# A cond-residual attention and GRU kernel: batch 1's rows kept in V's place during setup, V's first products behind the first scores, W_out's preparation spread over other engines

## The edit

Batch 1's x is loaded to the place of V's first half (`V[:, 0]`), ahead of W_q, with a semaphore of its own, and is squared, scaled and turned from there; `xb` is free for batch 2 after batch 0's transposes. On TensorE the transposes of batch 1's x and the turns of K and Q go ahead of `scores(0)`, all of V's products and the low part of Q's second product go behind it, and the 18 `warm` transposes go. The low parts of batch 1's x move from GpSimd to VectorE, and so do W_out's low parts, two of them in pass 1 and two in pass 2. VectorE's `high(0)` and `low(0)` come behind `keep_turned_p(3)`. ScalarE casts W_out in two halves, in passes 0 and 1, and W_q in two halves around `square_first(0)`. GpSimd adds the identity to W_out before its last reciprocal root of batch 0, once V's first copy is done.

```diff
             sem(n) for n in ("k_out", "k_blocks_in", "k_blocks_turned", "q_out", "q_blocks_in", "q_blocks_turned", "q_scaled"))
+        s_x1 = sem("second_x")
+        s_wl = sem("wo_low_parts")
         s_gd = [sem("first_gates0"), sem("first_gates1")]
...
             def load_x(b):
-                if b < 2:
-                    if b:
-                        sp.wait_ge(s_xT, 2 * b)
+                if b == 0:
                     sp.dma_start(xb, x[b].rearrange("(i p) d -> p i d", p=128)).then_inc(s_x, 16)
...
                 if b == 2:
-                    sp.wait_ge(s_xT, 4)
+                    sp.wait_ge(s_xT, 2)
                 else:
...
             load_w(1)
+
+            sp.dma_start(V[:, 0], x[1].rearrange("(i p) d -> p i d", p=128)).then_inc(s_x1, 16)
             load_w(0)
-            load_x(1)
             load_w(2)
...
                         c = 2 * half + k
-                        last = pe.transpose(v[:, k, 128 * i:128 * i + 128], xb[:, i, 128 * c:128 * c + 128], ident)
+                        rows = V[:, 0] if b == 1 else xb
+                        last = pe.transpose(v[:, k, 128 * i:128 * i + 128], rows[:, i, 128 * c:128 * c + 128], ident)
                 last.then_inc(s_xT, 1)
...
                 n = slice(g * D, (g + 1) * D)
-                pe.wait_ge(s_xlo, 2 * b + 1)
+                if b == 1:
+                    pe.wait_ge(s_xl0, 3)
+                else:
+                    pe.wait_ge(s_xlo, 2 * b - 1)
                 terms = [(c, xp, wp) for c in range(KC) for xp, wp in ((xh, wqh), (xl, wqh), (xh, wql))]
...
                 if (b, i) == (0, 0):
-                    pe.wait_ge(s_wi, 2 * KC)
+                    pe.wait_ge(s_wl, KC)
                 for c in range(KC):
...
+            bank_free(("rows", 1, 0))
+            x_transpose(1, 0, BANK["rows", 1, 0])
+            x_transpose(1, 1, 5)
             first_product(0, 0, 4, 0, 1, 2)
+            turn(0, 0, 1, 0)
             bank_free(("project", 0, 1, 0))
-            first_product(1, 0, BANK["project", 0, 1, 0], 0, 1, 2)
+            first_product(1, 0, BANK["project", 0, 1, 0], 0, 1)
+
+            pe.wait_ge(s_qk0[1], 1)
+            turn(0, 0, 0, 0)
+            turn(0, 1, 1, 1)
...
-            turn(0, 0, 1, 0)
-            passed(("rows", 1, 0))
-
-            pe.wait_ge(s_nrm, 1)
-            x_transpose(1, 1, 2)
+            scores(0)
+            first_product(1, 0, BANK["project", 0, 1, 0], 2)
+
             first_product(0, 2, 5, 0, 1)
-
-            pe.wait_ge(s_qk0[1], 1)
-            turn(0, 0, 0, 0)
-            turn(0, 1, 1, 1)
-            scores(0)
-
             first_product(1, 2, 4, 0, 1)
...
             first_product(1, 2, 4, 2)
-
-            emptied(pe, ("project", 0, 1, 0))
-            warm(18, 6)
             for p in range(NP):
...
                 v.wait_ge(s_rx, 2 * b + 2)
+                rows = V[:, 0] if b == 1 else xb
                 for i in range(2):
-                    v.tensor_scalar(xb[:, i, :], xb[:, i, :], rx[:, i:i + 1], None, ALU.mult).then_inc(s_xs, 1)
+                    v.tensor_scalar(rows[:, i, :], rows[:, i, :], rx[:, i:i + 1], None, ALU.mult).then_inc(s_xs, 1)
...
                 v.wait_ge(s_xt, b - 1)
-                v.wait_ge(s_xlo, 2 * b + half - 1)
+                v.wait_ge(s_xlo, 2 * b + half - 3)
                 for k in range(2):
...
-            def x_low(half):
+            def x_low(b, half):
                 h = slice(2 * half, 2 * half + 2)
-                v.wait_ge(s_xh0, 2 * half + 2)
-                v.tensor_tensor(xl[0][:, h, :], xf1 if half else xf, xh[0][:, h, :].bitcast(F32), ALU.subtract).then_inc(s_xl0, 1)
+                if b:
+                    v.wait_ge(s_xh, half + 1)
+                else:
+                    v.wait_ge(s_xh0, 4)
+                v.tensor_tensor(xl[b][:, h, :], (xf, xf1)[half], xh[b][:, h, :].bitcast(F32), ALU.subtract).then_inc(s_xl0, 1)
...
             def keep_first_v(i):
+
+                v.wait_ge(s_xT, 4)
                 v.wait_ge(s_qkv, 5 + i)
...
                                 oh[:, c:c + 2, q].bitcast(F32), ALU.subtract).then_inc(s_ol, 1)
+
+            def wo_low(c):
+                v.wait_ge(s_woh, c // 2 + 1)
+                v.tensor_tensor(wo_l[:, c, :], wout[:, c, :], wo_h[:, c, :].bitcast(F32), ALU.subtract).then_inc(s_wl, 1)
...
             first_affine(1, 1)
-            x_low(1)
+            x_low(0, 1)
             wq_low(1, 2)
             wq_low(1, 3)
-            wq_low(0, 0)
+            x_scale(1)
             squares(0, 0, 1)
...
             v.tensor_tensor(gqs, gqs, vT[:, 13:14], ALU.mult).then_inc(s_aff, 1)
-            for c in range(1, KC):
+            for c in range(3):
                 wq_low(0, c)
             squares(0, 1, 1)
-            x_scale(1)
+            wq_low(0, 3)
             normalize(0, 0, 1)
-            squares(0, 0, 0)
-            wq_low(2, 0)
-            wq_low(2, 1)
+            x_low(1, 0)
             keep_turned_k(0)
             normalize(0, 1, 1)
-            wq_low(2, 2)
+            squares(0, 0, 0)
             keep_turned_k(1)
-            wq_low(2, 3)
-            squares(0, 1, 0)
+            x_low(1, 1)
...
             maxima(0, 1)
+            for c in range(KC):
+                wq_low(2, c)
             keep_first_v(0)
             keep_first_v(1)
+            squares(0, 1, 0)
             recips(0)
...
                     normalize(n, 1, 1)
-                if p and n < NB:
+                if p > 1 and n < NB:
                     high(p - 1)
...
                 keep_turned_p(2 * p + 1)
-                if p == NP - 1:
+                if p in (1, NP - 1):
                     high(p - 1)
...
                     v.tensor_tensor(bias[:, 0:2 * D], bias[:, 0:2 * D], bhh[:, 0:2 * D], ALU.add).then_inc(s_bias, 1)
+                if b == 0 and w in (1, 2):
+                    wo_low(2 * w - 2)
+                    wo_low(2 * w - 1)
                 if b and w == 1:
...
             def square(b, i):
-                s.wait_ge(s_x, 16 * (b + 1))
+                if b == 1:
+                    s.wait_ge(s_x1, 16)
+                else:
+                    s.wait_ge(s_x, 16 * max(b, 1))
                 if b and i == 0:
...
                     s.wait_ge(s_ssx, 2 * b + i)
-                s.activation(xsq, xb[:, i, :], ACT.Square, accum_out=ssx[:, i:i + 1]).then_inc(s_ssx, 1)
+                s.activation(xsq, (V[:, 0] if b == 1 else xb)[:, i, :], ACT.Square, accum_out=ssx[:, i:i + 1]).then_inc(s_ssx, 1)
             def square_blocks(m):
-                s.wait_ge(s_x, 32 + 256 * (m - 1))
+                s.wait_ge(s_x, 16 + 256 * (m - 1))
                 if m == 2:
...
-            def wq_high(g):
+            def wq_high(g, *halves):
                 n = slice(g * D, (g + 1) * D)
                 s.wait_ge(s_lw[g], 16)
-                for c in (slice(0, 2), slice(2, 4)):
+                for k in halves:
+                    c = slice(2 * k, 2 * k + 2)
                     s.copy(wqh[:, c, n], wstage[:, c, n]).then_inc(s_ws, 1)
...
             s.copy(V[:, 1, 1, :], ps[:, 5, :]).then_inc(s_ca, 1)
-            wq_high(1)
+            wq_high(1, 0, 1)
             for c in range(KC):
                 first_x_high(c)
-            wq_high(0)
-            square_first(0)
             square(1, 0)
             square(1, 1)
+            wq_high(0, 0)
+            square_first(0)
+            wq_high(0, 1)
             square_first(1)
-            wq_high(2)
+            second_affine(0, BANK["rows", 1, 0])
+            second_affine(1, 5)
+            x_high(1, 0)
+            x_high(1, 1)
             square_first(2)
...
             s.copy(raw[:, 0, :], ps[:, 4, :]).then_inc(s_raw0, 1)
-            second_affine(0, BANK["rows", 1, 0])
-            second_affine(1, 2)
+            wq_high(2, 0, 1)
             s.wait_ge(s_qT, 2)
...
                          scale=gqs).then_inc(s_qk0[0], 1)
+            exps(0, 0)
             keep_raw(0, 1, 0)
+            exps(0, 1)
             square_raw(0, 1, 0)
-            x_high(1, 0)
-            x_high(1, 1)
-            exps(0, 0)
-            exps(0, 1)
             for p in range(NP):
...
                         x_high(m, 1)
-                if p == 0:
-                    s.wait_ge(s_wi, KC)
-                    s.copy(wo_h, wout).then_inc(s_woh, 1)
+                if p < 2:
+                    if p == 0:
+                        s.wait_ge(s_wi, KC)
+                    s.copy(wo_h[:, 2 * p:2 * p + 2, :], wout[:, 2 * p:2 * p + 2, :]).then_inc(s_woh, 1)
             keep_first_x1(F[2])
...
             rsqrt(0, 0, 0)
-            rsqrt(0, 1, 0)
-            x_low(1, 0)
-            x_low(1, 1)
+
+            g_.wait_ge(s_v, 1)
             g_.wait_ge(s_lwo, 16)
...
                 g_.tensor_tensor(w, w, ident, ALU.add).then_inc(s_wi, 1)
+            rsqrt(0, 1, 0)
...
                 rsqrt(n, 1, 1)
-                if b == 0:
-                    g_.wait_ge(s_woh, 1)
```

(2 more changed lines are left out.)

## What the kernel has to compute

```python
import jax, numpy as np

def _rms_norm(x, g):
    y = x * jax.lax.rsqrt(jnp.mean(x * x, axis=-1, keepdims=True) + 1e-6)
    return y * g

def attention(x, emb, W_emb, b_emb, g_norm, W_qkv, g_q, g_k, W_out):   # x (16, 256, 512), emb (16, 1, 512)
    scale, shift = jnp.split(emb @ W_emb + b_emb, 2, axis=-1)
    xn = _rms_norm(x, g_norm) * (1.0 + scale) + shift
    qkv = (xn @ W_qkv).reshape(b, n, 3, 16, 32)                          # 16 heads of 32
    q, k, v = (swapaxes(a, 1, 2) for a in moveaxis(qkv, 2, 0))
    q, k = _rms_norm(q, g_q), _rms_norm(k, g_k)
    attn = jax.nn.softmax(einsum('bhqd,bhkd->bhqk', q, k) * 32 ** -0.5, axis=-1)
    o = einsum('bhqk,bhkd->bhqd', attn, v) -> (b, n, 512)
    return o + o @ W_out

def gru(h, inputs, W_ih, W_hh, b_ih, b_hh):                             # 256 steps in order
    gi, gh = x_t @ W_ih + b_ih, h @ W_hh + b_hh
    r, z = sigmoid(i_r + h_r), sigmoid(i_z + h_z)
    n = tanh(i_n + r * h_n)
    h = (1.0 - z) * n + z * h

x = x + attention(x, cond[:, None, :], ...)
x = x + gru(cond, x, ...)                                               # all float32
```

## The kernel as it stood

| | before |
|---|---|
| median of 3 runs | 1703.67 us (1702.16 to 1703.89) |
| the profiled execution's own time | 1702.98 us |
| its span in the profile | 1701.2 us |
| granted TensorE clock, mean | 0.996 |
| busy: TensorE matmul, VectorE, ScalarE, GpSimd | 1666.0, 1170.8, 962.2, 426.9 us |
| TensorE busy in 0 to 80 us | 70.7 us |
| TensorE busy in 60 to 70 us | 6.54 us |

### Profiler output for the unedited kernel

How to read it: one execution, slowest core, us unless ns; L and a number is a source line. 1 busy time by engine, 2 the same in 40 slices (tenths; PEclk the granted TensorE clock), 3 DMA queues, 4 the chain that set the end, 5 groups by cost and what they waited for, 6 DMA issues and landing times.

```text
span 1701.2 us, 68277 instructions
## 1 busy us (share of the span) xinstructions
PE 1666.0 (98%) x28523; PEld 1224.8 (72%) x28523; DVE 1170.8 (69%) x4101; ACT 962.2 (57%) x3520; POOL 426.9 (25%) x484
## 2 busy tenths in 40 slices
PE   9899999999999998999999999999999999999996
PEld 6778887887878776666676666666666676666664
DVE  5888888888888875466666666666666666666665
ACT  5777777777777775244444444444444444444444
POOL 4544444444444432011111111111111111111111
PEclk9999999999999999999999999999999999999999
DMA  6144433333433326344433433433334334334331
GB/s 227 47 120 126 119 93 88 88 97 96 101 97 92 88 75 158 93 84 79 82 80 73 84 76 77 87 76 79 82 73 85 77 75 85 75 78 85 69 69 24
DMA packets 301963, 151.38 MB, mean 89 GB/s; under 512 B 142716, under 2 KB 281160, under 8 KB 301656
## 3 DMA queue, kind: packets, MB, share of 16 engines
q1 hardware_dynamic: 300272, 146.42, 38.7%
q10 hardware_dynamic: 1384, 0.60, 0.1%
HBM read 84.61 MB, written 62.13 MB: 86 GB/s over the span
## 4 chain that ended last, share of the span: by engine, by line
PE 92%; POOL 2%; issue 1%; SPq 1%; DVE 1%; DMA 1%; ACT 1%; POOLq 0%; DVEq 0%
PE ps L817 39%; PE ps L788 20%; PE ps L547 14%; PE ps L626 7%; PE ps L662 5%; PE ps L607 4%; PE ps L641 3%; POOL rq L1465 1%; PE ps L649 1%; DMA wstage<-in_L_cond_W_qkv_dram 1%; SPq L350 1%; PE ps L586 0%; POOL wo_l L1508 0%; DMA xscr<-x1s 0%; SPq L434 0%
## 5 line engine op out<-in xcount | busy, mean ns | idle before, releaser
L817 PE MATMUL ps<-whh,hT 128*32 128x192 f32 x16384 | 712.9, 326 | 11.8 <-DVE hT L1155 11.8
L817 PEld LDWEIGHTS ps<-whh,hT 128*32 128x32 f32 x16384 | 496.2, 110 | 209.9 <-DVE hT L1155 81.0
L1400 ACT ACTIVATE v<-ps 128x128 f32<-128x128 f32 x512 | 139.2, 272 | 433.9 <-PE ps L817 433.9
L788 PE MATMUL ps<-wih,x1T 128*32 128x256 f32 x6144 | 378.7, 381 | 0.7 <-ACT x1T L1297 0.7
L1534 POOL TENSOR_TENSOR outG<-hG,GI 128x128 f32<-128x128 f32 x256 | 117.6, 459 | 908.5 <-DVE hG L1148 908.5
L1129 DVE SCALAR_TENSOR_TENSOR v<-v,ps 128x64 f32<-128x64 f32 x512 | 113.3, 221 | 275.3 <-ACT v L1400 275.3
L788 PEld LDWEIGHTS ps<-wih,x1T 128*32 128x32 f32 x6144 | 199.7, 110 | 108.7 <-issue 2.7
L1278 ACT ACTIVATE P<-ps,nmx 128x256 f32<-128x256 f32 x496 | 229.7, 483 | 0.0
L1408 ACT ACTIVATE v<-v 128x64 f32<-128x64 f32 x512 | 131.1, 256 | 106.5 <-DVE v L1134 106.4
L1465 POOL TENSOR_TENSOR rq<-msq,mh 128x16 f32<-128x16 f32 x64 | 186.0, 2906 | 5.3
L919 DVE TENSOR_REDUCE nmx<-ps 128x4 f32<-128x1024 f32 x128 | 155.9, 1218 | 20.3 <-PE ps L607 20.0
(11 more groups left out here) (130 smaller groups left out, 1966.5 us busy)
## 6 DMA issues: line engine op xcount, KB each, us to landing
gscr<-nat SPq DMA_DIRECT2D x96, 256.0 KB, 2.9
GI<-gscr SPq DMA_DIRECT2D x124, 192.0 KB, 4.8
xres<-in_x_dram SPq DMA_DIRECT2D x32, 256.0 KB, 3.1
xscr<-x1s SPq DMA_DIRECT2D x32, 256.0 KB, 2.7
xblk<-x1s SPq DMA_DIRECT2D x128, 64.0 KB, 2.6
GI<-xscr SPq DMA_DIRECT2D x128, 64.0 KB, 2.5
out_dram<-outG SPq DMA_DIRECT2D x128, 64.0 KB, 2.2
x1n<-xblk SPq DMA_DIRECT2D x124, 64.0 KB, 2.4
```

The source lines that it names most:

```text
L788: last = pe.matmul(F[G % 2][q, n], x1T[:, tt % 2, j, c, :], wih[:, c, g * D + 256 * half:g * D + 256 * half + 256], start=(c == 0), stop=( ...
L817: last = pe.matmul(ps[32 * j:32 * j + 32, q, 0:192], hT[:, 32 * c:32 * c + 32], whg[:, c, :, 128 * j + 64 * q:128 * j + 64 * q + 64], star ...
L1400: s.activation(v_rz[:, q, :], ps[:, q, 64:192], ACT.Tanh, scale=0.5).then_inc(s_tr, 1)
```

## Forecast, written ahead of the run

In setup and the first three passes TensorE was taken to wait or turn filler, not set the pace; 3.5 (stall) + 1.5 (clock) + 2.3 (setup) - 0.3 (normalized Q) = 7.0 us, so 1696.7 us, between 1693.3 and 1700.5 us.

## Measured

Run time stayed within half a per cent, down by 0.42%.

With the change the kernel takes 1694.87 us (median of 8 runs, 1693.63 to 1699.75) against 1702.14 us for the kernel before (8 runs, 1701.85 to 1703.89): 7.27 us less, a ratio of 0.9958 (95% interval 0.9948 to 0.9967; the ratios in this document are not those of the two medians and can differ from them in the fourth place). The profiled execution took 1694.08 us, with a span of 1692.3 us and a mean granted clock of 0.999.

What follows compares the result with a forecast made beforehand.

Steps and rivals of the forecast that it cites:

- Setup: Before pass 1: V's products replace 18 idle transposes and a wait, first scores and exponentials come earlier; about 2.3 us gained.
- The stall in pass 1: TensorE's 3.9 us wait for VectorE's copy of turned P: about 3.5 us back, with GpSimd relieved and cast and subtraction later.
- The clock behind the stall: After the pass 1 stall, granted clock 0.55 for 3.5 us; at full clock that work takes about 1.5 us less.
- The wait for the normalized Q: TensorE's 1.1 us wait on GpSimd's roots: roots 5.6 us earlier, TensorE nearly 7, so perhaps 0.3 us worse.
- Everything behind about 75 us ... should only shift: After setup and the first three passes: the same instructions run, only earlier; no gain counted there.
- The strongest counter-case: Passes 0 to 2: VectorE sets the pace, TensorE stalls longer, clock falls, setup's gain lost; 1704.5 us, no separate chance given.

Runs made afterwards that it cites:

- setup's part alone: The changed kernel with W_out's casts, low parts and VectorE's order put back as in the kernel before: 1698.46 us, ratio 0.9983 to the kernel before.

## Review

### Why the prediction was right in its total, and where its terms were off

The prediction was 1696.7 us, 7.0 us of gain; the measured gain is 7.27 us. The main cause of it lies in the first 80 us. The first scores come 3.1 us sooner in setup. GpSimd is relieved of 5.6 us of work, so that a reciprocal root that it takes for the normalized Q, and for which TensorE waits in pass 2, comes earlier, and TensorE's stall of 3.9 us in pass 1 shrinks to 0.9, so that TensorE is there in time to use it. At the turn of the reciprocals in pass 3, a milestone in TensorE's timeline, the changed kernel is 5.6 us ahead (73.86 against 79.45 us), and with the passage from attention to the GRU made alike in both kernels (four DMA stores moved behind a load, see below) 5.19 us remain between them (1698.82 against 1693.63 us). The other 2 us come from the passage, for which the prediction counted nothing. So its total came out by luck: what it added up for the first 80 us, 7.0 us, was 1.4 to 1.8 us too much, and a term of 2 us was missing.

- **Setup, 2.3 us forecast: 2.3 measured, for one of the two reasons given.** With setup's part alone the kernel is 2.3 us ahead at that milestone (it takes 1698.46 us against 1702.06, which holds a share of the passage too). The second scores start 2.5 us earlier (40.58 against 43.08 us). The prediction named two reasons, filler that gives way to V's products and first scores that come earlier. The second is the cause: with the 18 filler transposes taken out of the old kernel and nothing else changed, the second scores still started at 43.06 us, behind a wait for the exponentials, and the time was the same (1701.94 us against 1702.06). What helps is that the first scores start at 32.64 us and no longer at 35.75, as V's first products no longer stand ahead of them and the turn of K is done sooner; V's products now fill the time that the filler filled.
- **The stall in pass 1, 3.5 of 3.9 us forecast: measured 3.0.** It fell from 3.90 to 0.88 us. The chain was as forecast: VectorE did the cast and the subtraction for W_out's operand ahead of its copy of turned P, and did them slowly beside GpSimd (1.35 and 1.37 us; 0.28 and 0.43 without it). With only their place changed the stall fell to 1.2 us, so the place is most of the stall; a normalization ahead of the copy, 1.69 us beside GpSimd and 0.68 without it, had a part in the rest. What is left of 0.88 us is for the most part the length of the copy itself, 0.69 us, behind the transposes that it copies, so in this order of work it could not have fallen to 0.4.
- **The clock behind the stall, 1.5 us forecast: the rate came back, the time did not.** The granted clock was 0.55 there, near the lower level of 1.2 GHz, behind 3.9 us in which TensorE did nothing, and it is 1.00 with the change; the products with V and the scores went from 1.94 and 1.76 us to 1.08 and 1.15, together 1.5 us. The Trainium skill, TensorE: Matmul & The Clock Gate, Part 1, says that TensorE's default state is the throttled one and that activity releases it; the trace agrees. But this is the step that failed: the prediction counted stall and clock as 5.0 us of TensorE's own time and took off only 0.3 us for the next engine in line. With W_out's part alone (its casts, its low parts and the new order, on the old setup) the milestone came 3.0 us earlier, not 4.7. TensorE, now sooner at the next scores, waited 0.65 us for the exponentials and 0.57 us for VectorE's scaled output (`rTs`), which had W_out's low parts ahead of it. These two waits cost nothing in the end, as TensorE still waited 0.3 us for the normalized Q behind them: it is GpSimd's root that lets it go on there. From the root ahead of the low parts to that root GpSimd's chain took 12.43 us in the old kernel and 8.65 us with W_out's part alone. That is 3.8 us less and not 5.6, because GpSimd then waited 0.9 us for a sum of VectorE's and worked 0.9 us longer beside VectorE's low parts. For the whole change the profiles add up: 2.2 us by which the chain starts earlier, plus 3.8, less 0.4 us lost in pass 3 around another wait for `rTs`, make the 5.6 us of the milestone.
- **The wait for the normalized Q, 0.3 us worse forecast: it fell from 1.1 us to 0.3.** The prediction had GpSimd's root 5.6 us earlier and TensorE nearly 7; measured, the root came 5.95 us earlier and TensorE was ready for it 5.2 us earlier (65.21 against 70.42 us). That this wait mattered is shown by the run in which only the order was changed, the cast and subtraction behind the copy and GpSimd left its 5.6 us of low parts: the stall fell to 1.2 us, the wait for Q grew to 4.3 us, since the root ended at 70.72 us and had ended at 70.60, the clock fell to 0.53 behind it, and the time was 1703.52 against 1702.06 us. So relieving GpSimd is the core of W_out's part, and the new place of the cast alone gains nothing. Whether the relief needs the new place to gain its 3 us is open: no run had the one without the other.
- **"Everything behind about 75 us ... should only shift": wrong by about 2 us.** At the passage from attention to the GRU, TensorE waits for a DMA load of x1; the load waits for a row store, and that store is issued behind four others (block stores of the batch before). Where the wait was 3.2 us (old kernel) the clock fell to 0.50, and the passage, from the last product with V to the first seed of the GRU, took 26.90 us; where it was 1.0 us (changed kernel) it did not fall, and the passage took 22.15 us. Moving those stores behind the load made the old kernel 3.5 us faster and the changed one 1.2 us (1694.87 to 1693.63 us). Why the changed kernel loses less there is shown by profiles only. The row store stood directly behind the block stores in the old one (0.05 us) and 1.3 us behind them in the changed one. There a cast of VectorE, ahead of the last passes, met the start of a fill (memset) of GpSimd, took 1.15 instead of 0.28 us, and the rows of x1 came about 1 us late behind it. The old kernel without its filler met the same in its profile (a cast of 1.36 us, the row store 1.9 us behind the block stores) and passed in 21.98 us. In the four profiles with the stores in their old place and a cast of 0.28 to 0.38 us the passage took 25.75 to 27.46 us. So in two profiles a delay of about 1 us stands ahead of a passage that is 3.6 to 5.5 us shorter than in the other four. No run varied that cast or that gap alone.

The strongest counter-case, VectorE becoming the pace of passes 0 to 2, came true only in the small waits just named: VectorE took the low parts in 1.3 us a pair, and its `rTs` behind them came 0.57 us late in pass 1 and 0.16 us in pass 3.

### What to carry to other kernels

When a stall is removed, look for the wait that it hid and for the engine whose chain ends next, as the gain is no larger than what that chain gives: moving one engine's work out of the way gained nothing until the other engine's 5.6 us were gone too. A wait of TensorE is worth more than its length where the clock falls behind it, and a gain is safe only once the next stage's handover is checked: here a few stores queued ahead of one load were worth 3.5 us. Filler that holds the clock over a real wait is not itself the cost; find what ends the wait. And one profile of a stage that comes out in two ways says little about a change: with the stage made alike in both kernels, the difference was 5.2 us and not 7.3.

### What the runs showed of the hardware

- VectorE's instructions that read SBUF twice took 1.69 instead of 0.68 us (128x512) and 1.37 instead of 0.42 us (128x256) while GpSimd subtracted from SBUF, and a cast from SBUF to SBUF 0.69 to 1.35 instead of 0.28 us; a copy from PSUM took its usual 0.68 us in the middle of the same stretch. The Trainium skill, SBUF — State Buffer, Who interferes with whom, says that an instruction of VectorE with two SBUF inputs contends with a GpSimd instruction that reads SBUF, and one with at most one SBUF input outside the two-port modes does not; the trace agrees for the subtractions and for the copy from PSUM, and no view shows in which mode the cast ran, which has one SBUF input and was slowed. It works the other way too: beside VectorE's low parts GpSimd's `msq` took 0.73 instead of 0.20 us and its root 3.22 instead of 2.90 us.
- The same cast took 1.15, 1.28 and 1.36 us in three profiles in which it started 0.05 to 0.3 us ahead of a fill of 0.95 us on GpSimd, and 0.28 to 0.38 us in four in which the fill was about to end. In the eighth it started 0.07 us ahead of the fill, took 0.28 us, and the fill took 1.10.
- The same row store of 256 KB took from 2.0 to 4.8 us from its issue to the load that waits for it, over the profiles of eight kernels, by what was queued ahead of it: 4.6 and 4.8 us directly behind four block stores, 4.1 us at 0.2 us behind them, 3.5 us at 0.6, 2.8 us at 1.3, 2.2 us at 1.9. The Trainium skill, DMA: Bandwidth & Descriptors, Queues, rings and completion order, says that each DMA engine consumes the descriptors of a ring in order; the trace agrees, since with the four block stores issued later the row store took 2.0 us in both kernels.
- In the profiles of eight kernels the stretch from the turn of x1 to the first seed took one of two lengths: 20.06 to 20.07 us in four of them, in which the turn had come 1.5 to 2.1 us behind the start of the last product with V, and 22.6 to 22.8 us in the four in which it had come 3.1 to 4.7 us behind. The clock is the difference: 1.00 in the one, down to 0.50 in the other.
